# A decoder layer: the softmax maxima split by VectorE, turned as bf16 in two halves, and a second pass 10 steps behind the first

**Profile.** One profiled execution on the slowest core, in us unless ns is written; L12 is line 12 of the kernel. 1 busy time (PEld: TensorE's weight loads), 2 busy tenths in 40 slices (PEclk: granted clock), 3 DMA queues, 4 the chain that ended last, 5 costly groups with the idle time before them and its releaser, 6 DMA issues.

```text
span 463.0 us, 8780 instructions
## 1 busy us (share of the span) xinstructions
PE 412.9 (89%) x3463; PEld 348.3 (75%) x3482; DVE 234.8 (51%) x627; ACT 149.0 (32%) x309; POOL 159.9 (35%) x236
## 2 busy tenths in 40 slices
PE   6899989797997989997988887799999999899991
PEld 6798568445754776575666677799998999899990
DVE  4779566786669585979784433112111221112310
ACT  1211521253745365635465421012121221121210
POOL 3636641263447344554543521102211112111121
PEclk9999999989998899999999999899999999999997
DMA  7940164465015500470101106695766787656100
GB/s 239 325 113 1 46 177 102 177 168 155 3 48 159 160 26 27 113 203 29 49 18 33 44 21 205 210 373 189 253 219 219 248 299 245 230 205 220 27 16 10
DMA packets 53112, 64.83 MB, mean 140 GB/s; under 512 B 5212, under 2 KB 47981, under 8 KB 53072
## 3 DMA queue, kind: packets, MB, share of 16 engines
q1 hardware_dynamic: 50080, 60.09, 41.5%
q0 software_dynamic: 2304, 3.85, 2.6%
q10 hardware_dynamic: 688, 0.33, 0.3%
HBM read 42.87 MB, written 9.51 MB: 113 GB/s over the span
## 4 chain that ended last, share of the span: by engine, by line
PE 56%; DVE 19%; DMA 10%; issue 6%; POOL 4%; ACT 3%; SPq 2%; DVEq 0%; POOLq 0%; ACTq 0%
PE bank L1207 11%; PE bank L1231 10%; PE bank L1011 4%; DMA region_q<-slots 4%; DMA out_dram<-region_q 3%; PE bank L1122 3%; PE bank L1097 3%; PE bank L1017 2%; PE bank L933 2%; DVE mx L751 2%; PE bank L943 2%; PE bank L1110 2%; PE bank L1076 2%; DVE x3n L789 2%; PE bank L1042 2%
## 5 line engine op out<-in xcount | busy, mean ns | idle before, releaser
L485 POOL DMA_INDIRECT out_dram<-region_q x32 | 29.1, 910 | 137.4 <-DVE region_q L871 132.5
L439 POOL TENSOR_SCALAR_AFFINE_SELECT pT<-pT 128x256 f32<-128x256 f32 (+1 forms) x96 | 47.8, 511 | 54.2 <-ACT pT L558 53.4
L862 DVE TENSOR_SCALAR region_q<-region_q 80x256 f32<-80x256 f32 x32 | 11.7, 406 | 105.5 <-DMA region_q<-slots 104.1
L558 ACT ACTIVATE pT<-bank 128x512 f32<-128x512 f32 x96 | 55.4, 598 | 24.5 <-PE bank L1076 15.5
L504 ACT ACTIVATE region_q<-bank 128x320 f32<-128x320 f32 (+1 forms) x40 | 18.8, 469 | 104.3 <-PE bank L1231 63.6
L751 DVE TENSOR_REDUCE mx<-bank 128x2 f32<-128x512 f32 x64 | 42.6, 681 | 2.7 <-PE bank L1042 2.6
L1231 PE MATMUL bank<-region_q,region_k 128*128 128x160 f32 x256 | 36.4, 300 | 0.0
L1207 PE MATMUL bank<-region_q,region_k 128*128 128x160 f32 x256 | 36.1, 299 | 0.0
L1207 PEld LDWEIGHTS bank<-region_q,region_k 128*128 128x128 f32 x256 | 35.2, 190 | 0.0
L1231 PEld LDWEIGHTS bank<-region_q,region_k 128*128 128x128 f32 x256 | 35.0, 190 | 0.0
L605 ACT ACTIVATE region_q<-bank 128x480 f32<-128x480 f32 (+1 forms) x32 | 16.1, 504 | 55.9 <-PE bank L1207 55.9
(11 more groups left out here) (156 smaller groups left out, 845.1 us busy)
## 6 DMA issues: line engine op xcount, KB each, us to landing
region_k<-in_L_ffn_w_dram SPq DMA_DIRECT2D x16, 1024.0 KB, 7.5
region_w<-in_L_ffn_w_dram SPq DMA_DIRECT2D x8, 1024.0 KB, 7.7
region_v<-in_L_ffn_w_dram SPq DMA_DIRECT2D x8, 1024.0 KB, 6.6
region_q<-parts SPq DMA_DIRECT2D x48, 128.0 KB, 2.5
region_k<-parts SPq DMA_DIRECT2D x48, 128.0 KB, 2.4
slots<-blank SPq DMA_DIRECT2D x1, 2600.0 KB, 16.1
region_q<-slots SPq DMA_DIRECT2D x16, 162.5 KB, 2.5
xs<-in_x_dram SPq DMA_DIRECT2D x4, 512.0 KB, 5.6
```

Of the source, the lines that this page charges most:

```text
L439: pool.affine_select(out=view, in_=view, compare_op=ALU.is_ge, fill=0.0, base=0, pattern=[[0, heads], [1, P]], channel_multiplier=-1).then ...
L485: pool.indirect_dma_start(out=out_rows, out_offset=bass.IndirectOffsetOnAxis(ap=xd[:, e % 3, j, D + 3:REC].bitcast(U32), axis=0), in_=yo[: ...
L558: act.activation(pT[:, n % 6, :], bank[2 + n % 2], ACT.Exp, scale=1.0 / D ** 0.5).then_inc(exp_ok, 1)
```

**Old kernel.**

- median of three runs: 470.23 us (466.16 to 472.7)
- the profiled execution: time, span: 464.78 us, 463.0 us
- TensorE busy: 412.9 us (89%)
- VectorE busy: 234.8 us (51%)
- ScalarE busy: 149.0 us (32%)
- GpSimd busy: 159.9 us (35%)
- granted TensorE clock, mean: 0.979

**Computes.**

```python
q = query @ wq + bq; k = key @ wk + bk; v = value @ wv + bv     # 16 heads of 16
scores = einsum('bqhd,bkhd->bhqk', q, k) - causal
attn = softmax(scores / sqrt(256), axis=-1)
out = einsum('bhqk,bkhd->bqhd', attn, v) @ wo + bo
```

**Patch.** The maxima of half the heads of a batch (8 of 16) are now negated and split into two bf16 parts by VectorE where they lie, after every sixth step. One step later TensorE transposes both parts as bf16 into bank 7, another step later ScalarE copies the result out, and the DMA follows. The second pass starts 10 steps after the first instead of 15; the projection pieces and the split of a piece are placed at other steps. The fillers of the tail cover 13 steps instead of 18.

```diff
-        mx = sb("mx", [P, 2, 2, H])
+        HH = H // 2
+        mx = sb("mx", [P, 2, 2, HH])
+        mneg = sb("mneg", [P, 2, 2, 2, HH], BF16)
...
-            def max_rows(b):
-                sp.wait_ge(m_ok, b + 1)
+            def max_rows(n):
+                b, s = divmod(n, 2)
+                sp.wait_ge(m_ok, n + 1)
                 for r in range(2):
-                    sp.dma_start(qst[KS + r:KS + r + 1, (b // 2) % 2, :, (b % 2) * S:(b % 2 + 1) * S], mrow[:, r, :]
-                                 ).then_inc(max_in[b % 2], 16)
+                    sp.dma_start(qst[KS + r:KS + r + 1, (b // 2) % 2, s * HH:(s + 1) * HH, (b % 2) * S:(b % 2 + 1) * S],
+                                 mrow[r * HH:(r + 1) * HH, s, :]).then_inc(max_in[s], 16)
...
+            def maxima_out(n):
+
+                b, s = divmod(n, 2)
+                act.wait_ge(m_pe, n + 1)
+                if b >= 1:
+                    act.wait_ge(max_in[s], 32 * b)
+                copy(mrow[:, s, :], bank7_b[0:H, 0:S]).then_inc(m_ok, 1)
...
             for T in STEPS:
+                if turned_at(T - 2) is not None:
+                    maxima_out(turned_at(T - 2))
                 if sums_at(T - 1) is not None:
                     heads_out(*divmod(sums_at(T - 1), NU))
...
-            def maxima_rows(b):
-
-                dve.wait_ge(m_pe, b + 1)
-                if b >= 1:
-                    dve.wait_ge(max_in[(b - 1) % 2], 32 * ((b - 1) // 2 + 1))
-                link(dve.tensor_scalar(mrow[:, 0, :], bank[7][0:H, 0:S], -1.0, None, ALU.mult))
-                dve.scalar_tensor_tensor(out=mrow[:, 1, :], in0=bank[7][0:H, 0:S], scalar=-1.0, in1=mrow[:, 0, :],
-                                         op0=ALU.mult, op1=ALU.subtract).then_inc(m_ok, 1)
+            def maxima_rows(n):
+
+                s = n % 2
+                dve.wait_ge(s_max, 3 * NU // 2 * (n + 1))
+                if n >= 2:
+                    dve.wait_ge(m_pe, n - 1)
+                link(dve.tensor_scalar(mneg[:, s, :, 0, :], mx[:, s], -1.0, None, ALU.mult))
+                dve.scalar_tensor_tensor(out=mneg[:, s, :, 1, :], in0=mx[:, s], scalar=-1.0, in1=mneg[:, s, :, 0, :],
+                                         op0=ALU.mult, op1=ALU.subtract).then_inc(neg_ok, 1)
...
-                if piece_at(T):
-                    split_piece(*piece_at(T))
+                if piece_at(T - 1):
+                    split_piece(*piece_at(T - 1))
...
-            def maxima_turned(b, T):
-                pe.wait_ge(s_max, 3 * NU * (b + 1))
+            def maxima_turned(n, T):
+                s = n % 2
+                pe.wait_ge(neg_ok, n + 1)
 
                 pieces_read(*next_piece(T))
-                if b >= 1:
-                    pe.wait_ge(m_ok, b)
-                for q in range(2):
-                    last = pe.transpose(bank[7][0:H, q * P:(q + 1) * P], mx[:, b % 2, q, :], ident)
+                if n >= 1:
+                    pe.wait_ge(m_ok, n)
+                for t in range(2):
+                    last = pe.transpose(bank7_b[0:H, t * P:(t + 1) * P], mneg[:, s, t].rearrange("p r h -> p (r h)"), ident_b[:])
                 last.then_inc(m_pe, 1)
-                turned[0] = b + 1
+                turned[0] = n + 1
...
-                if u == 0 and j == 0:
-                    pe.wait_ge(max_in[b % 2], 32 * (b // 2 + 1))
+                if u % (NU // 2) == 0 and j == 0:
+                    pe.wait_ge(max_in[u // (NU // 2)], 32 * (b + 1))
...
-                if B * BANKS < T < (B + 1) * BANKS + LEAD + PE_VISITS[0]:
-
-                    pe.wait_ge(m_ok, B)
+                if B * BANKS < T < B * BANKS + LAG + PE_VISITS[0]:
+
+                    pe.wait_ge(m_ok, 2 * B)
                     stay_warm(WARM_TAIL)
...
-                if turned_at(T) is not None:
-                    maxima_turned(turned_at(T), T)
+                if turned_at(T - 1) is not None:
+                    maxima_turned(turned_at(T - 1), T)
...
-LEAD = 3
+LEAD = 4
+LAG = BANKS // 2 + LEAD
...
-PIECES = (2, 4, 6, 8, 11, 13, 15, 18, 20, 22)
+PIECES = (0, 2, 4, 6, 8, 10, 12, 14, 16, 19)
...
-    t = T - BANKS - LEAD
+    t = T - LAG
...
-    return [(b, v) for b in range(B) for v, late in visits.items() if T == (b + 2) * BANKS + LEAD + late]
+    return [(b, v) for b in range(B) for v, late in visits.items() if T == (b + 1) * BANKS + LAG + late]
...
-    t = T
-    return t // BANKS if t % BANKS == LAST and 0 <= t < B * BANKS else None
+    n, r = divmod(T, BANKS // 2)
+    return n if r == BANKS // 2 - 1 and 0 <= n < 2 * B else None
```

More of the change, by code:

```diff
@@ L76, in decoder_layer @@
         pair = bank[5].rearrange("p (q c) -> p q c", q=2)
+        bank7_b = bank[7].bitcast(BF16)
         SCORE_BANK = (bank[0], bank[1], bank[6])
@@ L231, in decoder_layer @@
         rest_ok = sem("rest_ok")
-        s_pe, s_max, m_pe, m_ok = sem("s_pe"), sem("s_max"), sem("m_pe"), sem("m_ok")
+        s_pe, s_max, neg_ok, m_pe, m_ok = sem("s_pe"), sem("s_max"), sem("neg_ok"), sem("m_pe"), sem("m_ok")
         st_pe, exp_ok, sel_ok, pv_pe, ot_ok = sem("st_pe"), sem("exp_ok"), sem("sel_ok"), sem("pv_pe"), sem("ot_ok")
@@ L329, in _ @@
                     visit(b, v)
-                if turned_at(T) is not None:
-                    max_rows(turned_at(T))
+                if turned_at(T - 2) is not None:
+                    max_rows(turned_at(T - 2))
                 if piece_at(T):
@@ L742, in maxima @@
                 n = 3 * (NU * b + u) + j
+                s, h = divmod(U * u + (2 * (j - 1) if j else 0), HH)
                 dve.wait_ge(s_pe, n + 1)
-                if u == 0 and j == 0 and b >= 2:
-                    dve.wait_ge(m_pe, b - 1)
                 if j == 0:
-                    dve.tensor_reduce(mx[:, b % 2, 0, U * u:U * u + U],
+                    dve.tensor_reduce(mx[:, s, 0, h:h + U],
                                       SCORE_BANK[n % 3].rearrange("p (h k) -> p h k", h=U), AX, ALU.max).then_inc(s_max, 1)
                 else:
-                    h = U * u + 2 * (j - 1)
-                    dve.tensor_reduce(mx[:, b % 2, 1, h:h + 2],
+                    dve.tensor_reduce(mx[:, s, 1, h:h + 2],
                                       SCORE_BANK[n % 3].rearrange("p (h k) -> p h k", h=2), AX, ALU.max).then_inc(s_max, 1)
-            def maxima_rows(b):
-                dve.wait_ge(m_pe, b + 1)
-                if b >= 1:
-                    dve.wait_ge(max_in[(b - 1) % 2], 32 * ((b - 1) // 2 + 1))
-                link(dve.tensor_scalar(mrow[:, 0, :], bank[7][0:H, 0:S], -1.0, None, ALU.mult))
-                dve.scalar_tensor_tensor(out=mrow[:, 1, :], in0=bank[7][0:H, 0:S], scalar=-1.0, in1=mrow[:, 0, :],
-                                         op0=ALU.mult, op1=ALU.subtract).then_inc(m_ok, 1)
+            def maxima_rows(n):
[6 more added lines that the diff above has]
+                                         op0=ALU.mult, op1=ALU.subtract).then_inc(neg_ok, 1)
             def visit(b, v):
@@ L1250 @@
 BANKS = 3 * NU
-LAST = BANKS - 1
-LEAD = 3
+LEAD = 4
+LAG = BANKS // 2 + LEAD
 FIRST_PROJECTED = PAIRS - 2
@@ L1270 @@
 WARM_SLOTS = 120
-STEPS = range((B + 1) * BANKS + LEAD + max(POOL_VISITS.values()) + 1)
+STEPS = range(B * BANKS + LAG + max(POOL_VISITS.values()) + 1)
 def scored_at(T):
```

**After the run.** New time over old: 1.0593, so slower.

The changed kernel takes 493.93 us (median of four runs, 492.84 to 494.15), the kernel before 471.47 us in four runs: a ratio of 1.0593, 95% interval 1.0537 to 1.0648. The forecast was 463.5 us.

What follows compares the result with a forecast made beforehand. The prediction took TensorE as the bound where the change acts, with VectorE close behind. Its terms gave 470 - 5 - 4 + 3 = 464 us; it expected 463.5 us, range 455 to 471.

Steps and rivals of the forecast that it cites:

- The lag of 10 takes five second-pass steps out of that tail: In the tail after the first pass: five second-pass steps fewer, worth 8.5 us there, net gain about 5 us.
- VectorE no longer waits for the transposed maxima: On VectorE, 14.4 us in eight waits go; with the bubbles around a turn, 4 us gained at the end.
- New waits: At steps 0 and 12 of each pair, TensorE waits until ScalarE has read a projection piece: 3 us lost.
- The work is the same apart from three things: Whole kernel: nothing else changes besides the shorter tail (-5 us), VectorE's freed waits (-4) and new TensorE waits (+3).
- The rival to the other side: ScalarE's copies go ahead of its exponentials, each of sixteen turns costing 1.0 us more: 484 us; slower by over 2%, chance 0.09.

**Why the prediction was wrong.**

The main cause of the slowdown is the order of the DMAs in SyncE's program together with the shorter lag, and the prediction's sum had no term for it. The two small DMAs that bring a half's split maxima under the queries stand behind twelve DMAs of the stacked parts. In the longest wait SyncE took 10.41 us over twelve parts, 2.7 us of it waiting for VectorE to split the second six, the maxima went out 7.3 us after they were ready, and TensorE stood still for 5.58 us; six such waits came to 16.4 us. With these DMAs alone moved to ScalarE's queue, at the same lag, the kernel took 470.4 us instead of 493.93 us; with the lag alone put back to 15 steps it took 470.7 us. The kernel before stood at 468.41 us beside them.

Point by point:

- **"The lag of 10 takes five second-pass steps out of that tail", 8.5 us there and 5 us net.** From the maximum of step 94 to the experts' first load the kernel became 5.7 us shorter (44.7 against 50.4 us), at a clock of 0.92 against 1.00; with products in front of the waits, at 0.96, it was 44.4 us. The term was over-sized. The 25.4 us that were divided by fifteen reach past the last second-pass step, as these rows of the kernel before show: the fifteen steps begin from 245.31 to 264.35 us, 1.36 us apart, and five are worth 6.8 us.

```profile
245.31 0.40 PE L1072 MATMUL bank<-region_q,region_k 98*128 98x128 bf16 x4
...
264.35 0.39 PE L1076 MATMUL bank<-region_q,region_k 98*128 98x256 bf16 x2
```

And the net worth was not 5 us but nothing that can be measured: a lag of 10 with the DMAs on ScalarE (470.4 us) and a lag of 15 with them on SyncE (470.7 us) take the same time. What left the tail was lost again where both passes run.
- **"VectorE no longer waits for the transposed maxima", 4 us at the end with the idle times around a turn.** The 14.4 us of waiting for the turned maxima did go, but VectorE then waited for the next scores instead: its idle time before the row maxima was 9.0 us before (6.4 + 2.6), 29.9 us in the changed kernel, 26.8 us with the DMAs on ScalarE (24.8 + 2.0) and 27.8 us with the lag of 15 (13.9 + 13.9). So freeing it brought nothing that shows in the time: with the lag of 15 and all the rest of the change the kernel is 0.9% slower than before. Nor did the wait for the stacked keys shrink: there it was 4.7 us in three, against 3.4 us in three before. The prediction saw that VectorE "is not the only bound" and still counted 4 us.
- **"New waits" where a turn follows a projection piece, 3 us.** Right in kind and in place, counted too small: TensorE stood 6.1 us in five waits before the transposes, 1.54 us each in the three where ScalarE reads the piece twice (0.69 us each) and 0.73 and 0.78 us in the two where it reads once. The one old wait of this kind that the kernel before shows took 1.59 us. With the DMAs on ScalarE the five were 6.2 us.
- **The step that failed is the one left out.** "The work is the same apart from three things", says the prediction. Its sum had TensorE, VectorE and ScalarE, and put the arrival of the maxima at nothing without a look at SyncE. From a half's DMA to its use there are now three steps, four before, and SyncE has other issues in them. The changed `PIECES` line put 24 DMAs of the stacked parts into steps 10 to 16 of SyncE's program, so that the rows of step 13 stand behind twelve of them and those of step 19 behind all. Both could be read from the diff with the issue times of the trace before, where twelve parts took SyncE 7.69 to 10.99 us, waits for data included. What came in place of nothing was 16.4 us of waiting in the trace, and 23.5 us of time that went when the DMAs were moved.
- **The rival to the other side** held that ScalarE's copies would hold up ScalarE and TensorE by 1.0 us at each of sixteen turns, 484 us in all. It lies nearer to the measured 493.93 us than the forecast does, but by luck: ScalarE's copies took 0.37 us each, and the kernel that kept all sixteen and gave ScalarE 32 DMA issues as well took 470.4 us.
- **The clock was not priced at all.** From 76.4 to 320.4 us the mean granted clock was 0.93 in the changed kernel and 0.98 with products in front of four waits, and those products gave back 9.9 us.

On the queue, the Trainium skill says in "DMA: Bandwidth & Descriptors", section "Issuing engines are not separate DMA queues", that DMAs from several engines run on the same 16 DMA engines, and that spreading them only saves the time to initiate them, usually small beside the DMA. No run here tests the first half. The traces show an exception to the last part: the rows of the maxima stood 7.3 us on the issuing engine, behind issues and a wait for data, and were in use 2.7 us after their own issue; moving them to another engine took 23.5 us off the time.

On the clock, the Trainium skill says in "TensorE: Matmul & The Clock Gate", section "HAM oscillation — how this bites in real kernels", that waits for DMA between bursts of products bring the lower clock back, and that a stretch at the lower clock costs half its length. The trace agrees: by that rule the difference of 0.05 in mean clock over 244 us is 24.4 us at 1.2 GHz and an estimated 12.2 us lost, against the 9.9 us that the products in front of the waits gave back.

What stays open: 3.1 us of the longer span came before step 0, in unchanged code. The kernels with the DMAs on ScalarE, with the old pieces and with the products show 2.6, 2.5 and 3.6 us of it too, the one with the lag of 15 none (1.1 us less). The granted clock from 10 to 20 us parts them in the same way: 0.83 in the changed kernel and in the first two of these, 0.66 with the products, and 1.00 in the kernel before and with the lag of 15. By an estimate the stretch at 0.83 cost 1.7 us (0.17 of 10 us); why the clock fell there, and where the rest went, no run here tells. Nor was a kernel run with the turn moved out of a piece's step, so that the 6.1 us there are read from the trace and not shown to be recoverable; and why the change with its late DMAs mended still stands 0.6 to 0.9% behind the kernel before is not settled.

**What to carry to other kernels.**

When a change shortens the slack of a small DMA, follow it through the program of the engine that issues it: sum the issues ahead of it in that order, by their durations in the trace, together with the waits for data that stand between them, and not only the work of the engines that compute. Where others wait for a transfer, try to issue it from the engine that produces its data, as ScalarE did here. And where a new wait falls on TensorE, price the lower clock behind it as well: here it was an estimated 40% of the loss, and products in front of the waits gave that back.

**What the runs showed of the hardware.**

- The issue of a DMA took SyncE about as long for 4 KB as for 128 KB: 1.42 us for two of the maxima's, 3.78 us for six of the parts' (0.71 and 0.63 us each). Twelve parts took SyncE 7.69 us in one place of the kernel before, and 10.41 us in the changed kernel, 2.7 us of it waiting for data.
- ScalarE issued 32 DMAs of 0.63 us each (the median of the trace) beside its own work, and the kernel showed no cost for it: 470.4 us, as with SyncE and enough slack.
- One wait of 5.58 us was followed by a mean clock of 0.81 over the next 15 us; the same wait filled with products was followed by 1.00. Without that wait, with the DMAs on ScalarE, the clock fell as well, a little later: 0.50 from 120 to 125 us, after 5 us in which TensorE was busy for 2.45 us.
